# A gated-scan layer with two feed-forward blocks on 8 cores: six barriered stages rewritten as one program

## The edit

The kernel is written anew as one program of one block, with fixed addresses in on-chip memory, so that tiles of one phase take over those of the one before as semaphores release them.

- The scan loop has composition steps of W1c between its own products (COMPS: none for the first five tiles, then two a tile and one in every fourth; 47 of 64). The other 17 follow the loop. W1c goes to DRAM; W2c is composed after the first feed-forward block straight into on-chip memory.
- The larger factor table of each matrix is laid out on the host so that one gather takes 128 rows of 2048 values (32 gathers) in place of 128 rows of 1024 values (64 gathers). The softmax weight is one scalar per partition.
- Both feed-forward blocks are fused: up for 512 rows, then down for the same rows, with the hidden activations (mT, gT) and both weight matrices on chip.
- Rows become columns by DMA (dma_start_transpose, bf16) instead of by TensorE.
- g1 is multiplied into Wv and Wo and g2 into W1 on ScalarE; b1 and b2 become bias rows, summed on VectorE and one product. Two layernorms in a row are computed from one set of moments. The sigmoid is a tanh. The state is kept on all 128 partitions.

```diff
+FIRST = 5
+COMPS = [0 if k < FIRST else (1 if k % 4 == 3 else 2) for k in range(NT)]
+COMP0 = [sum(COMPS[:k]) for k in range(NT + 1)]
+NLOOP = COMP0[NT]
...
+            def cols_of_h(t):                                  # SyncE
+                e.wait_ge(s_h, t + 1)
+                if t >= 6:
+                    e.wait_ge(s_o, t - 5)
+                e.dma_start_transpose(hT3[t % 6], hrow[t % 3]).then_inc(s_hT[t % 6], 16)
...
+            def gather_b(n, i):                                # GpSimd
+                e.indirect_dma_start(blk[n % 2][:, i * 2048:(i + 1) * 2048], None, b1t_d,
+                                     bass.IndirectOffsetOnAxis(idxu[:, 0:1], 0),
+                                     element_offset=(n * 4096 + i) * 2048).then_inc(s_blk[n % 2], 16)
...
+            def state(k):                                      # TensorE
+                e.wait_ge(s_acc, k + 1)
+                pc = pm[k % 8][:, 127:128].to_broadcast([128, 128])
+                for n in range(2):
+                    mm = e.matmul(psC[:, n * 512:(n + 1) * 512], pc, vt[k % 2][:, n * 512:(n + 1) * 512],
+                                  start=True, stop=True)
+                mm.then_inc(s_sm, 1)
+            def compose(j):
+                n, i = j // 8, j % 8
+                if i == 0:
+                    e.wait_ge(s_blk[n % 2], 64 * (n // 2 + 1))
...
+                back = 1 if j < NLOOP + 1 else (2 if j < NLOOP + 2 else 3)
+                if j >= back:
+                    e.wait_ge(s_cev, j - back + 1)
+                for q in range(16):
+                    mm = e.matmul(cbank(j), resw[:, q * 1024 + i * 128:q * 1024 + (i + 1) * 128],
+                                  blk[n % 2][:, q * 512:(q + 1) * 512], start=(q == 0), stop=(q == 15))
+                mm.then_inc(s_cmm, 1)
...
+            for k in range(NT):
+                j = COMP0[k]
+                if k % 4 == 0:
+                    gate_den(k // 4)
+                num(k)
+                if k % 4 == 3 and k + 1 < NT:
+                    gate_cols((k + 1) // 4)
+                if j < COMP0[k + 1]:
+                    compose(j)
+                    j += 1
+                if k + 1 < NT:
+                    state(k)
+                    if k % 4 == 3:
+                        gate_bc((k + 1) // 4, 0)
+                    if k % 4 == 2 and k + 2 < NT:
+                        gate_z((k + 2) // 4)
+                    proj_v(k + 1)
+                    if k % 4 == 3:
+                        gate_bc((k + 1) // 4, 1)
+                if j < COMP0[k + 1]:
+                    compose(j)
+                if k + 1 < NT:
+                    proj_o(k + 1)
+            for j in range(NLOOP, 64):
+                compose(j)
...
+            for g in range(NG):
+                up(g)
+                if g == 0:
+                    e.wait_ge(s_b1p, 1)
+                for i in range(4):
+                    down(4 * g + i)
+            e.wait_ge(s_r2, 16)
+            for j in range(64):
+                n, fb, h = j // 8, j // 2, j % 2
+                if j % 8 == 0:
+                    e.wait_ge(s_blk2[n % 2], 64 * (n // 2 + 1))
+                if j >= 4:
+                    e.wait_ge(s_ce2, j - 3)
+                for q in range(16):
+                    mm = e.matmul(fcb[j % 4], blk2[n % 2][:, q * 512 + (fb % 4) * 128:q * 512 + (fb % 4 + 1) * 128],
+                                  resw2[:, q * 1024 + h * 512:q * 1024 + (h + 1) * 512],
+                                  start=(q == 0), stop=(q == 15))
+                mm.then_inc(s_cm2, 1)
...
+            for k in range(NT):                                # VectorE, long operations only
+                evac_o(k)
...
+                v.scalar_tensor_tensor(ab, stS[:, 0:1024], egc, psC, op0=ALU.mult, op1=ALU.add).then_inc(s_acc, 1)
...
+                if k + AHEAD < NT:
+                    stats(k + AHEAD)
+                v.wait_ge(s_th, k + 1)
+                v.wait_ge(s_acc, k + 1)
+                v.scalar_tensor_tensor(ab, ob, 1.0, ab, op0=ALU.add, op1=ALU.mult).then_inc(s_gt, 1)
+                if k + 1 < NT:
+                    v.wait_ge(s_sm, k + 1)
+                    v.scalar_tensor_tensor(stS[:, 0:1024], stS[:, 0:1024], dec, psC, op0=ALU.mult, op1=ALU.add)
...
+                v.scalar_tensor_tensor(xs[k % XR], ab, d[:, 2:3], xs[k % XR], op0=ALU.mult, op1=ALU.add).then_inc(s_xb, 1)
+                if k + 1 < NT:
+                    evac_v(k + 1)
```

More of the change, by code:

```diff
@@ L1 @@
 import numpy as np
-import ml_dtypes
-from contextlib import ExitStack
 import concourse.bass as bass
@@ L158, in build_program @@
[L158 to L169, removed]
@@ L185, in build_program @@
-    dv, ac, po = Count(s_dve), Count(s_act), Count(s_pool)
[L186 to L199, removed]
+    at = [16512]
@@ new lines, in small @@
+    def small(name, cols, dt=F32):
+        o = at[0]
+        at[0] = o + ((cols * (2 if dt == BF16 else 4) + 31) // 32) * 32
+        return nc.alloc_sbuf_tensor_at(name, [128, cols], dt, offset=o)[:, :]
+    cst = small("cst_sb", NCST)
+    ocb = small("ocb", 1, BF16)
+    wpr = small("wpr", 16, BF16)
+    powc = small("powc", 2)
+    zb8 = small("zb8", 8)
+    sw = small("sw", 2)
+    idxu = small("idxu", 2, U32)
+    b1p = small("b1p", 24)
+    st = [small(f"st{p}", 12) for p in range(2)]
@@ new lines, in build_program @@
+    mv = [small(f"mv{p}", 8) for p in range(8)]
+    zz = [small(f"zz{p}", 8) for p in range(2)]
+    aa = [small(f"aa{p}", 8) for p in range(2)]
+    mn = [small(f"mn{p}", 8) for p in range(2)]
+    ee = [small(f"ee{p}", 8) for p in range(2)]
+    ln = [small(f"ln{p}", 8) for p in range(2)]
+    lg = [small(f"lg{p}", 8) for p in range(2)]
+    gg = [small(f"gg{p}", 4) for p in range(2)]
+    cc = [small(f"cc{p}", 4) for p in range(2)]
+    eg = [small(f"eg{p}", 4) for p in range(2)]
+    dd = [small(f"dd{p}", 2) for p in range(4)]
@@ new lines, in build_program, with arena @@
+    de = [small(f"de{p}", 2) for p in range(4)]
+    dn = [small(f"dn{p}", 4) for p in range(2)]
+    dq = [small(f"dq{p}", 8) for p in range(2)]
+    mv2 = [small(f"mva{p}", 6) for p in range(2)]
+    mv3 = [small(f"mvb{p}", 6) for p in range(2)]
+    mv4 = [small(f"mvc{p}", 6) for p in range(2)]
+    assert at[0] <= 24544, at[0]
+    def arena(name, cols, dt, kb):
+        return nc.alloc_sbuf_tensor_at(name, [128, cols], dt, offset=24544 + int(kb * 1024))[:, :]
+    tri, ones, msk = cst[:, C_TRI:C_TRI + 128], cst[:, C_ONE:C_ONE + 128], cst[:, C_MSK:C_MSK + 128]
@@ new lines, in build_program @@
+    rows = nc.alloc_sbuf_tensor_at("rows_sb", [1, 2 * D + 2], F32, offset=24544 + 189 * 1024)[:, :]
+    lrw = arena("lrw", 512, F32, 80)
+    jnk = arena("jnk", 256, F32, 82)
+    tks = arena("tks", 64, F32, 83)
+    osc = arena("osc", 128, F32, 83.25)
+    wst = [arena(f"wst{p}", 512, BF16, 196 + p) for p in range(4)]
+    hT3 = [t.rearrange("p (c t) -> p c t", c=8) for t in hT]
+    w1st = [arena(f"w1st{p}", HA, F32, 152 + 12 * p) for p in range(2)]
+    accw = arena("accw", HA, F32, 176)
+    hib = arena("hib", HA, BF16, 188)
@@ new lines, in _ @@
+            e.dma_start(cst, cst_d).then_inc(s_cst, 16)
+            e.dma_start(lrw, lrow_d.partition_broadcast(128)).then_inc(s_lrw, 16)
+            e.dma_start(rows, rows_d).then_inc(s_rows, 16)
+            for s in START:
+                if s[0] == "x":
+                    load_x(int(s[1:]))
+                    continue
+                u = chunk_no(s)
+                if u >= 4:
+                    e.wait_ge(s_wsc, u - 3)
+                    e.wait_ge(s_wac, u - 3)
+                w = wv_d if s[0] == "v" else wo_d
+                c = u % 8
+                e.dma_start(stg[u % 4], w[c * 128:(c + 1) * 128, :]).then_inc(s_stg[u % 4], 16)
+                if s in ("v3", "v5", "v7", "o1", "o3"):
+                    cols_of_h({"v3": 0, "v5": 1, "v7": 2, "o1": 3, "o3": 4}[s])
@@ new lines, in _ @@
+            e.dma_start(w1st[1], w1a_d[128:256, :]).then_inc(s_w1st[1], 16)
+            for u in range(3):
+                load_xa(u)
+            for p in (2, 3):
+                e.wait_ge(s_xst[p], 16 * 4)
+            for c in range(2, 8):
+                store_pair(done)
+                done += 1
+                e.wait_ge(s_w1s, c - 1)
+                e.wait_ge(s_w1a, c - 1)
+                e.dma_start(w1st[c % 2], w1a_d[c * 128:(c + 1) * 128, :]).then_inc(s_w1st[c % 2], 16)
+                if c >= 4:
+                    cols_of_h2(c - 4)
+                    load_xa(c - 1)
@@ new lines, in _ @@
+            e.wait_ge(s_xst[4], 16 * 4)
+            while done < 32:
+                store_pair(done)
+                done += 1
+            for p in range(2):
+                e.wait_ge(s_cst2[p], 32 * 16)
+            e.dma_start(b2bc, b2a_d.partition_broadcast(128)).then_inc(s_b2, 16)
+            e.wait_ge(s_w1s, 8)
+            e.wait_ge(s_w1a, 8)
+            for u in range(2):
+                load_xr(u)
+                load_xo(u)
```

(254 more changed lines are left out.)

1758 lines of the change are left out of this document (672 added, 1086 removed).

## The program it belongs to

```python
# per sequence: S=4096, D=1024, f32; LN = layernorm without scale
xin = LN(x); h = LN(xin) * g1 + b1
v, zo = h @ Wv + bv, h @ Wo + bo
log_f, log_i = log_sigmoid(h @ Wf + bf), log_sigmoid(h @ Wi + bi)
F = cumsum(log_f)
scores[t, s] = exp(log_i[s] + F[t] - F[s]) for s <= t, else 0
xb = xin + sigmoid(zo) * (scores @ v) / (scores.sum(-1) + 1e-6)
h2 = LN(xb) * g2 + b2
m = leaky_relu(h2 @ W1 + b1c, 0.01) ** 2            # 1024 -> 3072
x1 = x + LN(xb + m @ W2 + b2a)                      # 3072 -> 1024
# composed weights: top 32 of 256 experts, softmax weights w_k, rank 64
W1c = sum_k w_k A1[k] @ B1[k]                       # 1024 x 4096, inner length 32*64 = 2048
W2c = sum_k w_k A2[k] @ B2[k]                       # 4096 x 1024
out = x1 + LN(gelu(LN(x1) @ W1c) @ W2c)
```

## The kernel as it stood

| | |
|---|---|
| median of 3 runs | 3908.76 us (3888.62 to 3961.53) |
| profiled execution | 3900.68 us |
| span of the slowest core in it | 3899.1 us, mean granted clock 0.834 |
| TensorE matmul busy | 2663.9 us, 68% |
| VectorE / ScalarE / GpSimd busy | 1209.1 / 979.5 / 470.3 us |
| DMA moved | 372.12 MB, mean 95 GB/s |
| composition, first to last product (L282) | 128.8 to 725.3 us |
| scan, transposes of L469, first to last | 763.0 to 1831.2 us |
| first block, up (L868) and down (L1012) | 1965.4 to 2393.2 and 2473.7 to 2806.9 us |
| second block, up (L1136) and down (L1243) | 2881.6 to 3350.6 and 3391.2 to 3867.2 us |

### One profiled run, no edit

One profiled execution on the slowest core, in us unless ns is written; L12 is line 12 of the kernel. 1 busy time (PEld: TensorE's weight loads), 2 busy tenths in 40 slices (PEclk: granted clock), 3 DMA queues, 4 the chain that ended last, 5 costly groups with the idle time before them and its releaser, 6 DMA issues. The chain is left out here.

```text
span 3899.1 us, 36321 instructions; the slowest of 8 cores (3803.4 to 3899.1 us)
## 1 busy us (share of the span) xinstructions
PE 2663.9 (68%) x11992; PEld 1230.0 (32%) x11992; DVE 1209.1 (31%) x2538; ACT 979.5 (25%) x2021; POOL 470.3 (12%) x535
## 2 busy tenths in 40 slices
PE   3679188544444434445088895699759999599996
PEld 3334033221112112112044342244324444244442
DVE  0000000133333333333156663355532222023323
ACT  2111111123333233333277774000013333100000
POOL 2220411101111111111200001010000000001000
PEclk9989599766666666667589998799969999799998
DMA  4771843400000010000422214656343221534341
GB/s 100 106 102 61 137 97 76 89 22 33 33 31 24 33 33 22 33 27 16 109 91 109 92 65 137 187 216 226 125 173 119 108 98 76 216 108 162 114 157 54
DMA packets 105044, 372.12 MB, mean 95 GB/s; under 512 B 12792, under 2 KB 29819, under 8 KB 93308
## 3 DMA queue, kind: packets, MB, share of 16 engines
q0 software_dynamic: 60736, 209.75, 20.3%
q1 hardware_dynamic: 44124, 160.04, 11.5%
HBM read 294.26 MB, written 125.83 MB: 108 GB/s over the span
## 5 line engine op out<-in xcount | busy, mean ns | idle before, releaser
L282 PE MATMUL PS<-PB 128*128 128x512 bf16 x2048 | 462.5, 388 | 203.3 <-issue 203.2
L478 PE MATMUL PS<-PB 128*128 128x512 bf16 x1024 | 302.2, 448 | 357.6 <-ACT PB L709 357.6
L1243 PE MATMUL PS<-PB 128*128 128x512 bf16 x2048 | 459.7, 384 | 56.9 <-DMA PB<-g_scr 40.3
L1136 PE MATMUL PS<-PB 128*128 128x512 bf16 x2048 | 449.5, 381 | 1.1 <-DVE PB L1160 1.1
L1012 PE MATMUL PS<-PB 128*128 128x512 bf16 x1536 | 333.6, 380 | 62.0 <-DMA PB<-w2a 62.0
L868 PE MATMUL PS<-PB 128*128 128x512 bf16 x1536 | 352.1, 389 | 16.8 <-ACT PB L918 16.1
L282 PEld LDWEIGHTS PS<-PB 128*128 128x128 bf16 x2048 | 203.2, 99 | 462.2 <-issue 231.6
L1243 PEld LDWEIGHTS PS<-PB 128*128 128x128 bf16 x2048 | 201.7, 99 | 315.0 <-issue 85.6
L1136 PEld LDWEIGHTS PS<-PB 128*128 128x128 bf16 x2048 | 201.0, 98 | 238.7 <-issue 5.1
L478 PEld LDWEIGHTS PS<-PB 128*128 128x128 bf16 x1024 | 102.0, 109 | 521.2 <-issue 458.1
L1176 ACT ACTIVATE PB<-PS 128x512 bf16<-128x512 f32 x256 | 152.8, 597 | 312.3 <-PE PS L1136 312.3
(11 more groups left out here) (171 smaller groups left out, 2520.9 us busy)
## 6 DMA issues: line engine op xcount, KB each, us to landing
PF<-xb_scr SPq DMA_DIRECT2D x16, 2048.0 KB, 13.1
g_scr<-PB POOLq DMA_DIRECT2D x32, 1024.0 KB, 4.2
PB<-g_scr SPq DMA_DIRECT2D x32, 1024.0 KB, 6.1
m_scr<-PB POOLq DMA_DIRECT2D x16, 1536.0 KB, 5.4
PB<-m_scr SPq DMA_DIRECT2D x8, 3072.0 KB, 12.6
PF<-x SPq DMA_DIRECT2D x32, 512.0 KB, 4.3
xb_scr<-PF POOLq DMA_DIRECT2D x32, 512.0 KB, 3.9
PF<-x POOLq DMA_DIRECT2D x32, 512.0 KB, 5.4
```

The lines of the kernel that those rows point to most:

```text
L282: mm = e.matmul(PS[j % 4], l, r, start=(q == 0), stop=(q == 15))
L478: e.matmul(PS[2 + n], hfm[t % 3][:, c * 128:(c + 1) * 128], w[:, c * 1024 + n * 512: c * 1024 + (n + 1) * 512], start=(c == 0), stop=False)
L1136: mm = e.matmul(PS[BANK[fb % 4]], w1c_b[:, c * FF + fb * 128: c * FF + (fb + 1) * 128], xnfm[g % 2][:, c * GW:(c + 1) * GW], start=(c == 0 ...
L1243: mm = e.matmul(PS[i * 2 + n], gq[q][:, k * 512 + i * 128: k * 512 + (i + 1) * 128], w2c_b[:, fb * 1024 + n * 512: fb * 1024 + (n + 1) * 512],
```

## On the chip

The edit saved 34.7% of the run time.

The changed kernel takes 2540.03 us (median of 10 runs) against 3968.18 us for the kernel before in the same series; the ratio is 0.653, 95% interval 0.6504 to 0.6557. The profiled execution took 2542.23 us with a span of 2540.7 us on the slowest core. On 8 cores some executions are slowed on one die (one of the changed kernel took 2890.5 us), and the ratios here leave them out.

What follows compares the result with a forecast made beforehand. TensorE was taken as the limit in the feed-forward stages and starved elsewhere, the second composition as gather-bound. Start 85, loop 530, remaining composition 100, first block 705, second composition 320, second block 905, tail 10: 2,655 us; predicted 2,660, range 2,480 to 2,900.

Steps and rivals of the forecast that it cites:

- TensorE was short of work outside the feed-forward stages: Whole kernel before: TensorE is the limit in the feed-forward stages and starved elsewhere, busy 130.78 of 300 us in the scan.
- Products at 217 ns, some 10,370 of them, 2,250 us: Whole changed kernel: some 10,370 products of 128x512 remain on TensorE, 217 ns each, taking 2,250 us.
- forecast 705: First feed-forward block: 3,072 products with small stalls take 705 us.
- forecast 905 and 10: End of the kernel: the fused second feed-forward block, 4,096 products, takes 905 us and the tail 10 us.
- The loop at 530 us: Changed scan: at most 15 us of products and 10 us of VectorE passes a tile; with gate work and waits, 530 us.
- 47 of the 64 composition steps fill the waits of the scan: Changed scan: 47 of 64 composition steps occupy time in which TensorE had waited; no separate gain was given.
- The old scan loop at 1,180 us, 37 us a tile: Scan of the kernel before: its loop was put at 1,180 us, 37 us a tile.
- Start 85 us: Start of the changed kernel: top-k, weight scaling and first tiles take 85 us.
- The rest of composition and W1's load 100 us: Between scan and first feed-forward block: 17 composition steps and the rest of W1's load take 100 us.
- The second composition bound by its gather, 320 us: After the first block: 40 us of a 280 us gather at 143 GB/s hidden; with last products and load contention, 320 us.
- Transposes by DMA as the danger (3,980 us if each took 40 us): Scan loop and first block: slow row-to-column transfers make each last 1,280 us, the kernel about 3,980; chance of slower 0.03.

## Afterwards

### Why the prediction was right, and where it was not

The prediction was 2,660 us with a range of 2,480 to 2,900; the kernel takes 2540 us (ratio 0.653). Its direction and its picture hold: TensorE was short of work outside the feed-forward stages, and the kernel after is close to its products at 217 ns each. Two steps missed: the price of the second composition, and what composition inside the scan loop was there to fill.

**The main cause is that the scan no longer runs through a ring of handoffs between engines.** In the kernel before, a tile of the scan took 35.3 us, one pass waiting for the next across four engines, while no engine was busy for more than 44% of the time. From the last composition product to the first product of the feed-forward block 1240 us passed (725.3 to 1965.4): 1079 us from the first to the last product of the projections, and 161 us ahead of and behind them, mostly stage boundaries. In the changed kernel with all composition taken out of the loop, the scan loop lasted 398 us. That is 842 of the 1358 us by which the profiled spans differ, about 681 for the loop itself and 161 for its boundaries. The rest, from the same traces: both compositions 596.5 us before (539 us on core 3 of the same execution, so this term depends on the core), and 246 + 255 us in that run (with the load of W1 hidden in it), 95 us less; the start 25 us less; interleaving composition with the scan 43 us in the profiled spans (2583.3 against 2540.7); the first block 230 us and the second 123 us less.

That the ring was the limit, and neither TensorE's low clock nor one engine's work, is shown on the kernel before itself. With a sixth buffer for the normed rows and the sigmoid moved behind the next tile's norm, with the same products, it took 3715.69 us, ratio 0.959, and the scan's projections took 922 us in place of 1079, at a clock of 0.68 in place of 0.65. The low clock cost little: in the kernel before, after a wait of 12.4 us, the first eight products of a tile took 3.43 us at a granted clock of 0.53 and the next eight 1.90 us at 1.00, so 1.5 us of the 35.3 us, and 2.4 us in another tile. How the remaining part of the scan's gain divides among gates for four tiles at once, rows turned by DMA, six tiles of look-ahead and fewer passes was not separated; only the sigmoid was, 75 us when put back alone into the loop without composition.

Step by step, forecast and measured:

- *Products at 217 ns, some 10,370 of them, 2,250 us.* Held. The fused second block made its 4,096 products in 885 us, 216 ns each; the first block's 3,072 took 686 us with its small stalls (forecast 705). From the first product of the second block to the end of the kernel it was 895 us (forecast 905 and 10).
- *The loop at 530 us, from at most 15 us of products and 10 us of VectorE passes a tile.* 500 us measured, right for the most part. TensorE was busy for 436 of them at a clock of 0.92, VectorE for 306, 9.6 us a tile.
- *47 of the 64 composition steps fill the waits of the scan.* The waits were gone for the most part without them: with the composition behind the loop the loop takes 398 us, a tile in its chain 10.2 us. 163 us of composition products (47 steps of 3.46 us) cost 102 us inside the loop, and with the composition moved out the kernel took 45 us longer.
- *The old scan loop at 1,180 us, 37 us a tile.* The trace has 1079 us from the first to the last product of its projections and 35.3 us a tile. The sum of the forecast does not use this number.
- *Start 85 us.* 102 us measured: TensorE waited 16.5 us for the choice of the experts, 28.7 us in four waits for the first rows turned to columns, and 17.4 us for a bias sum on VectorE.
- *The rest of composition and W1's load 100 us.* 103 us measured.
- *The second composition bound by its gather, 320 us.* This step failed. It took 255 us: one wait of 30.7 us for the first gathered rows and then 1,024 products in 225 us, 219 ns each, so behind the first wait it is bound by TensorE and not by the gather, and the DMA engines were busy for 0.61 of the stretch. The forecast divided 40 MB of f32 rows by 143 GB/s. But for a load that changes the type the profile counts what lands: in the kernel before, the load of Wv is 512 KB of f32 a piece and is listed with 256 KB, its bf16 size. So the 143 GB/s, taken where rows of f32 were gathered into bf16, were bytes of bf16 for the most part. Counted the same way, the second composition's gathers are 8 MB of f32 and 16 MB of bf16, 24 MB, or 168 us at that rate, part of it hidden behind the last group of the first block. That is under the 222 us of the products. It is the largest error of the sum, 65 of the 115 us between the 2,655 us added up and the time measured.
- *Transposes by DMA as the danger (3,980 us if each took 40 us).* They landed 4.8 us after issue in the scan, 3.1 us in the first block and 6.6 us (four tiles at once) in the second, as medians; the longest took 21.0 us in the scan and 23.4 us in the first block. Seven waits of TensorE, 59.7 us in all, are put down to them: the four at the start, 28.7 us, and three in the loop, 31.0 us, the longest 19.8 us. The Trainium skill, page "Advanced Engine Details and Errata", section "X-Bar Transpose (TRN2)", says that transposes by DMA are as fast as regular ones. The trace agrees only roughly: from issue to landing a transposed tile of 256 KB took 4.8 us where a plain load of x of 512 KB took 4.0 us, and 3.1 us in the first block where a plain store of 256 KB took 2.2 us.

The feed-forward gain was read from the traces alone; no run takes it apart. In the first block of the kernel before, the two boundaries were 81 and 74 us with TensorE all but idle, and the f32 transposes 40 us of busy time; in the second, the boundary was 40 us, the transposes 37 us, and the end behind the last product 32 us, where it is now 11. These sum to 293 of the 353 us; the other 60 us are not explained.

### What to carry to other kernels

Where no engine is busy for half of a stage and TensorE's clock is low, look in the timeline for the pass that closes the ring, the loop of waits from one tile to the next. In the kernel before it was a norm that waited for the residual of five tiles back, and one buffer with a new order gave 4% of the whole kernel for a few lines. Shorten the chain first and fill it with other work afterwards: the filling was worth 45 us here, the shortening about 681, and the removal of the boundaries around the scan 161. When a rate is taken from a profile to price a transfer that changes the type, find out on a known transfer whether it counts bytes read or bytes written.

### What was unexpected of the hardware

- In the scan of the kernel before, the first eight 128x512 products behind a wait of 12.4 us start 0.43 us apart, at the lower level of the clock (1.2 GHz; granted 0.53 over them), and the others of the tile 0.22 us apart, at the upper level (2.4 GHz; granted 1.00). The Trainium skill, page "TensorE: Matmul & The Clock Gate", section "Wait — 56ns, not 53.3ns?", gives 426.7 and 215.7 ns for the two levels, and the rows agree (0.43 us here; 16 products in 3.45 us, 216 ns each, in the changed scan with the composition taken out of its loop).
- A power of one column of 128 values on GpSimd took 625 to 755 ns on average, and one of two columns 1.42 us. With the multiply behind it and the two passes of ScalarE, a tile's norm in that loop took 4.6 us from the start of the power to the normed rows (301.32 to 305.88), unseen only because it is done six tiles ahead.
- A DMA transpose of 128 x 1024 occupied SyncE's queue for 1.23 us at issue (median), a plain DMA of the same loop for 0.33 to 0.53 us. Beside the load of W1 single transposes occupied it for up to 12.06 us.
- A VectorE pass of 128x1024 that took 0.81 us alone took 1.97 us (median) beside an element-wise pass of GpSimd, in the old scan with a sixth buffer; with the order changed as well, so that the two no longer met, it took 0.81 us again.
